# Weight preparation and four dense stages: one straight block instead of a preparation block and tile loops

**Profile.** How to read it: one execution, slowest core, us unless ns; L and a number is a source line. 1 busy time by engine, 2 the same in 40 slices (tenths; PEclk the granted TensorE clock), 3 DMA queues, 4 the chain that set the end, 5 groups by cost and what they waited for, 6 DMA issues and landing times. The chain is left out here.

```text
span 1155.4 us, 21107 instructions
## 1 busy us (share of the span) xinstructions
PE 1019.9 (88%) x7390; PEld 643.1 (56%) x7390; DVE 819.9 (71%) x1501; ACT 499.9 (43%) x1090; POOL 270.9 (23%) x415
## 2 busy tenths in 40 slices
PE   1788899888997999962679999999999999998998
PEld 1676677667785887841224444444444444336887
DVE  2889978889875666654578888888878788604575
ACT  1322223222111333320246777777777777771111
POOL 1223377433221566563200000000000000000021
PEclk7799999999998999985599999999999999998999
DMA  9400000000001233329625554545455554400012
GB/s 272 177 0 0 1 1 0 1 0 1 1 0 37 56 87 91 95 82 141 122 46 90 93 93 92 96 93 92 93 94 91 95 92 78 56 1 1 0 55 92
DMA packets 58302, 75.22 MB, mean 65 GB/s; under 512 B 16232, under 2 KB 28904, under 8 KB 58224
## 3 DMA queue, kind: packets, MB, share of 16 engines
q1 hardware_dynamic: 51264, 71.54, 29.1%
q10 hardware_dynamic: 6960, 2.65, 1.6%
HBM read 56.98 MB, written 16.78 MB: 64 GB/s over the span
## 5 line engine op out<-in xcount | busy, mean ns | idle before, releaser
L1269 DVE TENSOR_REDUCE att_part_max<-att_ring 128x2 f32<-128x1024 f32 (+3 forms) x384 | 349.7, 954 | 99.5 <-PE att_ring L1093 51.9
L1195 ACT ACTIVATE att_probs<-att_scores 128x512 f32<-128x512 f32 (+3 forms) x768 | 326.1, 497 | 150.4 <-PE att_scores L1122 135.2
L1119 PE MATMUL att_scores<-att_q_rows,att_k_rows 99*128 99x512 bf16 (+3 forms) x768 | 204.4, 333 | 6.5 <-DMA att_q_rows<-att_neg_turned 3.7
L1086 PE MATMUL att_ring<-att_k_max,att_q_max 64*128 64x512 bf16 (+3 forms) x768 | 119.0, 344 | 45.3 <-DMA att_k_max<-k_parts 27.4
L1135 PE MATMUL att_o<-att_probs,att_v_rows 128*32 128x512 f32 (+3 forms) x1536 | 157.9, 498 | 0.7 <-ACT att_probs L1195 0.5
L1119 PEld LDWEIGHTS att_scores<-att_q_rows,att_k_rows 99*128 99x128 bf16 x768 | 68.0, 98 | 133.1 <-ACT att_probs L1195 90.4
L1086 PEld LDWEIGHTS att_ring<-att_k_max,att_q_max 64*128 64x128 bf16 x768 | 35.0, 94 | 130.9 <-issue 70.5
L1232 POOL TENSOR_TENSOR att_neg_parts<-att_neg,att_one 128x32 bf16<-128x32 f32 x16 | 4.0, 250 | 419.0 <-DVE att_neg L1274 419.0
L1122 PE MATMUL att_scores<-att_ident_b,att_triangle 128*128 128x128 bf16 x512 | 101.2, 223 | 0.0
L371 PE MATMUL ffn_y_bank<-w_hi,ffn_xt_lo 128*128 128x512 f32 x192 | 80.1, 417 | 0.7 <-DVE x L547 0.4
L373 PE MATMUL ffn_y_bank<-w_hi,ffn_xt_hi 128*128 128x512 f32 x192 | 76.0, 396 | 0.0
(11 more groups left out here) (165 smaller groups left out, 1925.6 us busy)
## 6 DMA issues: line engine op xcount, KB each, us to landing
att_q_rows<-q_parts SPq DMA_DIRECT2D x96, 128.0 KB, 4.4
att_k_rows<-k_parts SPq DMA_DIRECT2D x90, 128.0 KB, 6.9
att_q_max<-q_parts SPq DMA_DIRECT2D x128, 64.0 KB, 2.3
att_k_max<-k_parts SPq DMA_DIRECT2D x120, 64.0 KB, 2.2
q_parts<-qkv_parts SPq DMA_DIRECT2D x48, 128.0 KB, 2.3
k_parts<-qkv_parts SPq DMA_DIRECT2D x48, 128.0 KB, 2.3
x<-in_L_attn_data SPq DMA_DIRECT2D x4, 1024.0 KB, 12.6
out<-x SPq DMA_DIRECT2D x16, 256.0 KB, 2.0
```

What stands on the lines that cost most here:

```text
L1086: last = nc.tensor.matmul(bank[:, s, 0:w], q_max[buf][r, hp, i * P:(i + 1) * P], k_max[buf][r, hp, half * D:half * D + w], start=True, sto ...
L1119: last = nc.tensor.matmul(bank[:, 0:z - a], k_rows[buf][0:ROWS + 3, h, j * P:(j + 1) * P], q_rows[buf][0:ROWS + 3, h, a:z], start=True, st ...
L1195: nc.scalar.activation(probs[t % NPROB][:, h, 0:z - a], scores[n % NSCORE][:, 0:z - a], ACT.Exp, scale=float(HD) ** -0.5).then_inc(exped, 1)
L1269: nc.vector.tensor_reduce(part_max[:, :, hp, i, half], bank[:, :, 0:w], AX.X, ALU.max).then_inc(ring_done, 1)
```

**Starting point.**

| | before |
|---|---|
| time, median of 3 (lowest to highest) | 1157.47 us (1157.25 to 1159.66) |
| the profiled execution: its time, its span | 1157.17 us, 1155.4 us |
| busy: TensorE matmul, VectorE, ScalarE, GpSimd | 1019.9, 819.9, 499.9, 270.9 us |
| mean granted clock of TensorE | 0.951 of full speed |
| HBM read, written | 56.98 MB, 16.78 MB |

**Task.**

```python
x = x + 0.5 * L0_ffn(layernorm(x))    # base matmul + bias, top-2 of 8 rank-16 LoRA experts
x = x + L0_attn(layernorm(x))         # block-masked weight: x @ (W * mask).T + bias
x = x + 0.5 * L0_ffn(layernorm(x))
x = x + 0.5 * L1_ffn(layernorm(x))    # x @ (wscale * sign(W) + wbias).T
x = x + L1_attn(layernorm(x))         # causal attention, 32 heads of 16, rotary
x = x + 0.5 * L1_ffn(layernorm(x))
# L0_ffn on a token: logits = x @ W_router.T; rw, sel = top_k(logits, 2); softmax(rw)
#   h = x @ A[e].T;  out = x @ W_base.T + b_base + 2.0 * sum over e of w[e] * (h[e] @ B[e].T)
```

**Modification.**

`prepare_weights` is gone; `dense_stages` takes the inputs and runs preparation and four layers in one block. All loops over tiles become straight code in pairs of tiles. Transposes go through one list of jobs (a weight chunk, the experts' matrices, or a tile of x) that share two banks; the first LoRA weight and the router come ahead of the first tiles, the others are put between the tiles of later pairs. Normalising moves from VectorE to ScalarE (as scale and shift), the gates are computed for two tiles in one instruction each, the bias is added by GpSimd one pair ahead, y has three banks instead of two, statistics run six tiles ahead. Loads go over the sync and scalar queues in another order. The two loops of `project_qkv` become straight code that skips tiles past the end, and the out-projection transposes `g.vo` without a copy.

```diff
@@ the order of the jobs @@
+    first_jobs = [("w", LORA_FFN, c) for c in range(KC)] + [("a",), ("r",)]
+    side_jobs[0] = [("b",)]
+    for n, k in enumerate((SPARSE, BIN_FFN)):
+        for c in range(KC):
+            side_jobs[3 + 2 * n + c // 2].append(("w", k, c))
+    SUMS, MASKED, SIGNED, SCALED = 1, 2, 2, (2, 3)
...
+    jobs = first_jobs + [("x", 0), ("x", 1)]
+    for q in range(PAIRS):
+        mine = [("x", 2 * q + 2)] * (2 * q + 2 < LAST) + side_jobs[q][:1] + [("x", 2 * q + 3)] * (2 * q + 3 < LAST) + side_jobs[q][1:]
...
@@ sync queue: loads @@
+        sp.dma_start(nat[LORA_FFN], chunked("L0_ffn_W_base")).then_inc(s_base, 16)
+        load_x(0)
+        sp.dma_start(raw_b[:], ...).then_inc(s_b, 16)
+        load_x(1)
+        sp.dma_start(same_block[:], ins["same_block"]).then_inc(s_same, 16)
+        sp.dma_start(mask[:], chunked("L0_attn_mask")).then_inc(s_mask, 16)
+        sp.dma_start(nat[SPARSE], chunked("L0_attn_weight")).then_inc(s_sparse_in, 16)
+        load_x(2)
...
+        sp.dma_start(nat[BIN_FFN], chunked("L1_ffn_weight")).then_inc(s_bin, 16)
+        load_x(3)
...
@@ TensorE, one pair of tiles @@
+    for q in range(PAIRS):
+        T = 2 * q
+        if is_lora(T):
+            experts_down(T)
+            experts_down(T + 1)
+        later = pair_jobs[q]
...
+        if is_lora(T - 1):
+            experts_up(T - 2)
+            experts_up(T - 1)
...
+        project(T)
+        for j in later[:2]:
+            transpose(j)
+        project(T + 1)
+        for j in later[2:]:
+            transpose(j)
+        if is_lora(T):
+            transpose_hw(q)
+        if ins is not None and q == SUMS:
+            pe.wait_ge(s_sums, KC)
+            pe.wait_ge(s_same, 16)
+            pe.wait_ge(x_done, T)
+            nc.tensor.matmul(y_bank[(T + 2) % NY][:, 0:NBLK], same_block[:], block_sum[:], start=True, stop=True).then_inc(s_onmap, 1)
...
@@ ScalarE @@
+    def normalise(T):
...
+        nc.scalar.activation(xn[T % NN][:], g.x[:, T % TILES, :], ACT.Identity,
+                             bias=shift[T % NS][:], scale=rstd[T % NS][:]).then_inc(xn_ready, 1)
...
@@ GpSimd, one pair of tiles @@
+        inverse_deviation(T + AHEAD)
+        add_bias(T + 2)
+        inverse_deviation(T + AHEAD + 1)
+        add_bias(T + 3)
...
@@ VectorE, one pair of tiles @@
+        if is_lora(T - 1):
+            rest_of_hw(q - 1)
+        elif T:
+            add_to_x(T - 1)
+        later = pair_jobs[q]
+        if is_lora(T):
+            statistics(T + AHEAD, 2)
+            best_two(q)
+            gates(q)
+            if is_lora(T - 1):
+                add_to_x(T - 2)
+                add_to_x(T - 1)
+            for j in later[:1]:
+                finish_job(j)
+        else:
...
+        for j in later[1:]:
+            finish_job(j)
+        if ins is not None and q == SUMS:
+            block_sums()
+        if ins is not None and q == MASKED:
+            apply_mask()
```

More of the change, by code:

```diff
@@ L53, in then_wait @@
         self.wait(eng)
[L55 to L80, removed]
@@ L252, in dense_stages @@
-def dense_stages(nc, g, kinds, tag, out=None):
+def dense_stages(nc, g, kinds, tag, ins=None, out=None):
+    NX, NY, NN, NS = 3, 3, 4, 8
+    AHEAD = 6
+    LAST = len(kinds) * TILES
+    PAIRS = LAST // 2
     with ExitStack() as ctx:
@@ new lines, in is_lora, with is_normed, lora_before, normed_before @@
+        def is_lora(T):
+            return 0 <= T < LAST and kind(T) == LORA_FFN
+        def is_normed(T):
+            return T < LAST and kind(T) != OUT_PROJ
+        def lora_before(T):
+            return sum(1 for k in range(T) if is_lora(k))
+        def normed_before(T):
+            return sum(1 for k in range(T) if is_normed(k))
+        def biased_before(T):
+            return sum(1 for k in range(T) if kind(k) in g.bias)
+        has_lora = LORA_FFN in kinds
+        stats = [sb(f"stats{p}", [P, 6]) for p in range(4)]
@@ L296, in dense_stages @@
+            chosen = sb("chosen", [P, 2, 2, E])
+            weight = sb("weight", [P, 2, 2, E])
+            share = sb("share", [P, 2, E])
+            logits = [sb(f"logits{p}", [P, 2, E]) for p in range(2)]
+            hw = [sb(f"hw{p}", [P, 2, E, RANK]) for p in range(2)]
+            hwt_hi = [sb(f"hwt_hi{p}", [P, 2, P], F32R) for p in range(2)]
+            hwt_lo = [sb(f"hwt_lo{p}", [P, 2, P], F32R) for p in range(2)]
         mv_ready, rstd_ready, xn_ready, xt_ready, hi_ready, lo_ready = (sem(n) for n in (
@@ new lines, in dense_stages, with by_chunk, rounded @@
+        jobs = first_jobs + [("x", 0), ("x", 1)]
+        pair_jobs = {}
+        for q in range(PAIRS):
+            mine = [("x", 2 * q + 2)] * (2 * q + 2 < LAST) + side_jobs[q][:1] + [("x", 2 * q + 3)] * (2 * q + 3 < LAST) + side_jobs[q][1:]
+            pair_jobs[q] = list(range(len(jobs), len(jobs) + len(mine)))
+            jobs += mine
+        at = {job: j for j, job in enumerate(jobs)}
+        def by_chunk(up):
+            return up[:].rearrange("q (p c) -> q c p", c=KC)
+        def rounded(j):
+            return sum(1 for job in jobs[:j] if job[0] in "wxb")
@@ L356, in experts_down @@
+            def experts_down(T):
+                L = lora_before(T)
+                pair = ra_bank[L // 2 % 2]
+                pe.wait_ge(sum_ready, L + 1)
+                at_least(pe, hw_ready, L // 2 - 1)
+                if L == 0:
+                    pe.wait_ge(lo_ready, at["r",] + 1)
+                for c in range(KC):
+                    last = nc.tensor.matmul(pair[:, L % 2, :], xt_sum[T % 2][:, c, :], g.ra[:, c, :],
                                             start=(c == 0), stop=(c == KC - 1))
@@ L398, in _, with project @@
[L398 to L403 removed]
+            def project(T):
+                k = kind(T)
+                pe.wait_ge(lo_ready, at["x", T] + 1)
+                at_least(pe, x_done, T - NY + 1)
+                if ins is not None and T == 2 * SUMS + 2:
+                    pe.wait_ge(s_map, 1)
+                if T % TILES == 0 and ("w", k, 0) in at:
+                    pe.wait_ge(lo_ready, at["w", k, KC - 1] + 1)
+                for c in range(KC):
+                    hi, lo = xt_hi[T % NX][:, c, :], xt_lo[T % NX][:, c, :]
+                    nc.tensor.matmul(y_bank[T % NY][:], lo, g.w_hi[k][:, c, :], start=(c == 0), stop=False)
+                    nc.tensor.matmul(y_bank[T % NY][:], hi, g.w_lo[k][:, c, :], start=False, stop=False)
+                    last = nc.tensor.matmul(y_bank[T % NY][:], hi, g.w_hi[k][:, c, :],
+                                            start=False, stop=(c == KC - 1 and k != LORA_FFN))
+                last.then_inc(multiplied, 1)
@@ new lines, in transpose_hw, with experts_up @@
+            def transpose_hw(q):
+                n = lora_before(2 * q) // 2
+                pe.wait_ge(hw_ready, n + 1)
+                at_least(pe, hwt_lo_ready, n)
+                for i in range(2):
+                    last = nc.tensor.transpose(hw_pair[:, i, :], hw[n % 2][:, i, :, :].rearrange("p e r -> p (e r)"), g.ident[:])
+                last.then_inc(hwt_ready, 1)
+            def experts_up(T):
+                n, i = divmod(lora_before(T), 2)
+                if T == 0:
+                    pe.wait_ge(lo_ready, at["b",] + 1)
+                pe.wait_ge(hwt_lo_ready, n + 1)
+                bank = y_bank[T % NY]
+                nc.tensor.matmul(bank[:], hwt_lo[n % 2][:, i, :], g.up_hi[:], start=False, stop=False)
+                nc.tensor.matmul(bank[:], hwt_hi[n % 2][:, i, :], g.up_lo[:], start=False, stop=False)
+                nc.tensor.matmul(bank[:], hwt_hi[n % 2][:, i, :], g.up_hi[:], start=False, stop=True).then_inc(y_ready, 1)
@@ L417, in tile @@
-            def tile(s, t, T, p):
-                on = neighbour(kinds, s, t, 1)
-                if on is not None:
-                    round_x(on[0], T + 1, 1 - p)
-                back = neighbour(kinds, s, t, -1)
-                if back is not None and lora[back[0]]:
-                    L = T - 1 + experts_before(back[0])
-                    act.wait_ge(hwt_ready, L + 1)
-                    nc.scalar.copy(hwt_hi[1 - p][:], hw_bank[1 - p][:]).then_inc(hwt_hi_ready, 1)
-                if lora[s]:
-                    L = T + experts_before(s)
-                    act.wait_ge(top_ready, L + 1)
-                    nc.scalar.activation(ratio[p][:], top[p][:, 0:1], ACT.Exp, bias=top[p][:, 1:2], scale=-1.0).then_inc(ratio_ready, 1)
@@ L432, in tile_and_side @@
-            def tile_and_side(s, t, T, p):
-                tile(s, t, T, p)
-                for u in side_chunks(s, t):
+            def normalise(T):
+                if not is_normed(T):
+                    return
+                act.wait_ge(rstd_ready, normed_before(T) + 1)
+                if T >= NN and is_normed(T - NN):
+                    act.wait_ge(xt_ready, at["x", T - NN] + 1)
+                nc.scalar.activation(xn[T % NN][:], g.x[:, T % TILES, :], ACT.Identity,
```

(219 more changed lines are left out.)

515 lines of the change are left out of this document (203 added, 312 removed).

**Effect.** Faster: a run takes 5.1% less time than it did.

| | before | after |
|---|---|---|
| time, median (lowest to highest) | 1157.36 us (1156.25 to 1159.66) | 1097.97 us (1096.49 to 1098.65) |
| ratio, with its 95% interval | | 0.9485 (0.9471 to 0.9498) |
| span of the profiled execution | 1155.4 us | 1096.9 us |

The kernel is 59.4 us faster, 2 us more than the far end of the predicted range. The page of the changed kernel: busy us, share of the span, instructions.

A forecast was written before the change was run, and what follows sets the result against it. It took the kernel as bound by TensorE projecting nothing until 48.5 us and by its waits for VectorE's gates in LoRA tiles. Sum: 1157.5 - 28 - 21 + 10 - 3 = 1115 us, range 1100 to 1130.

The forecast's parts named there:

- early start: Start of kernel: only first LoRA weight, router and two x tiles precede first projection, near 20.5 us; minus 28 us.
- LoRA tile: LoRA stages: without the share instruction TensorE sets the tile, 6.0 to 5.35 us, times 32 tiles; minus 21 us.
- side work: Between tiles: nine weight jobs, about 5 us of TensorE, and about 5 us of waits; plus 10 us.
- Q/K/V and the end: Q/K/V stage stops preparing tiles past its end, out-projection is turned without a copy; minus 3 us.

**Why the prediction was wrong in size.**

The kernel was predicted at 1115 us and took 1097.97, 17 us less. The direction was right, and so was the early start. The step that failed is the LoRA tile: the prediction put minus 21 us on it, and it gave about minus 41. What slowed the tile was counted as work that paired gates would remove, where it was mostly a stall of VectorE behind GpSimd. The side work between the tiles was put too low as well, plus 10 us against plus 15.5, so that part of the first error was hidden. By the traces the terms come to - 27.6 - 41.0 + 15.5 - 5.2 = - 58.3 us, where the prediction had - 28 - 21 + 10 - 3.

- **The main cause: denser LoRA tiles.** Two small edits of the kernel before (its loops written out, and GpSimd's bias addition put behind the gates) took 39.2 us off by themselves, with the preparation where it was and LoRA tiles of 4.92 us. With the old preparation put back ahead of the new dense stages the kernel took 1109.96 us against 1159.88 before: 49.9 us of gain remain without any overlap of preparation and tiles. A LoRA tile of the kernel before was set by VectorE's own work in order, 6.03 us a tile in the first LoRA stage and 6.35 in the loop of the second; in the changed kernel a pair of the second stage takes 9.94 us with TensorE busy throughout, 4.97 us a tile.
- **LoRA tile (said: from 6.0 to 5.35 us, 0.65 us times 32, minus 21): mis-sized by half.** The second LoRA stage alone gave 22.6 us, 1.4 us a tile; the first, with the plain stage behind it, gave 18.4 once the 15.5 us of side work are taken out. Both ends of the sum were off. Before, the 6.0 us came from five instructions counted in 30 us, where starts read from the timeline give 6.03 and 6.35. After, TensorE's floor (the time a tile takes when TensorE never waits) was put together from terms that came out too high (1.1 us for eight down matmuls, where sixteen take 2.02) and rounded up to 5.35, where it is 4.92 to 4.97.
- **What made VectorE late was not seen.** The prediction had the second share instruction, which spreads a gate over the eight experts (1.27 us), go away with the new gates. In truth most of it was a stall: an instruction on 8 elements, 0.29 us by itself, that was held up by GpSimd's bias addition of 1.26 us starting at the same moment. Letting GpSimd add the bias after the gates in the kernel before, and nothing else, made the instruction 0.285 us and the kernel 30.6 us faster. Writing the loops out alone gave 12.0 us, both together 39.2. So pairing the gates and moving normalising were not needed to bring a LoRA tile without weight jobs to TensorE's floor. The Trainium skill (SBUF — State Buffer, "Who interferes with whom") states that VectorE and GpSimd share one pair of SBUF ports under an exclusive lock: a VectorE instruction with two SBUF inputs contends with a GpSimd instruction that reads SBUF, and against one in a two-port mode whoever issues first has the pair for the whole instruction while the other waits. The traces agree in length (1.30 against 0.285 us for the same instruction, its end 0.04 us behind the bias addition); that the ports are the reason, and in which mode the instruction ran, no run here shows.
- **The stall is still there in the changed kernel**, once per pair, on another gate instruction (1.13 us instead of 0.16). It costs nothing where TensorE sets the pair: with the bias after the gates there the second LoRA stage kept its 9.93 us a pair. Where VectorE sets it, in the pairs with weight jobs, it costs a microsecond: they fell from 12.87 to 11.85 us.
- **Early start (said: first projection at 20.5 us, minus 28): right.** The first down matmul moved from 46.12 to 18.50 us, 27.6 us earlier; the first projection stands at 22.8 because the down matmuls of two tiles now come ahead of it.
- **Side work (said: plus 10): too small.** Seven pairs of the first LoRA stage take 85.1 us (18.50 to 103.61) where 9.94 each would be 69.6: plus 15.5, of which 4.0 lie in the first three pairs and 11.5 in the four with two weight jobs. Two weight jobs cost a pair 2.9 us, and about half of that is not transposing: TensorE waits 1.55 us for a transpose bank that VectorE clears late (6.2 us in four pairs). That eats most of what denser tiles give in the first LoRA stage: from its first down matmul to that of the second LoRA stage only 2.9 us were gained. Net of it the overlap is worth 27.6 - 15.5 = 12.1 us by the traces; with the old preparation put back the kernel was 10 to 13 us slower.
- **Q/K/V and the end (said: minus 3): about right.** 3.5 us lie behind the fourth stage, 1.7 in it. This is read from the traces; no run isolates it.
- **Moving normalising to ScalarE** is worth about 7.8 us in the changed kernel (1105.75 us with it back on VectorE). All of it lies ahead of the second LoRA stage, less than half of it in the pairs with weight jobs; part of the rest is a lower granted clock in that execution (0.92 against 1.00 from 18.5 to 56 us).

Left open: a third bank for the transposes, or weight jobs put into stages where TensorE does not wait for VectorE, was not tried. Pairing the gates, the third bank for y, the earlier statistics and the order of the loads were never changed alone, so what each of them gives is not shown.

**What to carry to other kernels.**

When a small VectorE instruction is several times longer than its twin, look at what GpSimd does in the same moment before counting the instruction as work: moving the start of the other instruction can be most of the gain, here 30.6 us for one wait. Ask of a relieved engine what it sets: a stall of 1 us per tile cost 30 us where VectorE set the tile, and one of 1 us per pair cost nothing where TensorE was full. Preparation put between tiles is not free where a slower engine must clear shared banks; price it by what the pair gets longer by, not by the matmuls it adds.

**What the runs showed of the hardware that was not expected.**

- A VectorE instruction of 8 elements per partition took 1.30 us beside a GpSimd addition of 128x512, and 0.285 us when that came later. Normalising two tiles on VectorE took 1.98 us instead of 1.00 beside a GpSimd subtraction of 128x512. Additions with one operand in PSUM were not touched: with the bias moved behind the gates it ran beside the additions to x (GpSimd from 232.89 us, the addition to x from 232.62), and those kept 0.69 us.
- In the looped tiles VectorE stood idle 0.24 us ahead of the statistics and 0.28 to 0.40 us ahead of normalising; written out as straight code both gaps are gone, and the kernel was 12.0 us faster (9.2 in the profiled executions).
